# A graph layer in split fp32: one step of four of the loads with a single product multiplied whole, and a fourth slot for loads

## The chip, the cores and the metric

The kernel runs on one core of a Trainium2 chip. The metric is the device time of one execution in microseconds. The engines of the core are named as the profile names them: PE (matrix multiply, with its weight loads as PEld), DVE (vector), ACT (scalar), POOL (GpSimd), SP (it issues transfers). DMA moves data between the chip's main memory and its on-chip memory (SBUF); PSUM is the small memory into which PE writes.

## The reference

All data is fp32. `x` and `h` are 8192x128, `adj` is 8192x8192 (256 MiB), `W` is 128x128.

```python
x = layernorm(x + 0.9 * (adj @ x) + 0.1 * h)
A_hat = adj + eye(8192)
d = A_hat.sum(axis=1) ** -0.5
A_norm = d[:, None] * A_hat * d[None, :]
x = layernorm(x + (A_norm @ x) @ W.T + b)
```

There are two products with `adj`, and the second one needs the result of the first. The degrees come out of the first product, since a column of ones is carried in `x`. The second product is made as `adj @ u`, where `u` is the normalised, scaled `x` already multiplied by `W`.

## The kernel before

**Blocks and loads.** `adj` is cut into 16 rows of blocks (512 rows of the matrix each) and 8 groups of 1024 columns. One load is one row of blocks by one group: four quadrants of 512 KB, two issued by SP and two by ACT, 2.10 MB together. It lands in one of three slots of the tile `chunk` (`SLOTS = 3`, load k in slot k % 3). Each load is worked off in four steps (`SPL = 4`), and a step covers two tiles of 128 columns (`PAIR`).

**A step.** TensorE here gets fp32 precision from three products of a cheaper kind. DVE transposes a part of the slot in 32x32 blocks, in place or into the PSUM tile `a_ps` (`turn`). ACT rounds the result to `a_hi` (`make_hi`), and POOL, or DVE where the data stands in PSUM, subtracts `a_hi` and leaves the rest as `a_lo` (`make_lo`). PE then multiplies `a_hi` by the high and by the low half of x or u, and `a_lo` by the high half: six matmuls of 512 columns for one product. Every third step goes through PSUM (`to_psum`, `s % 3 == 2`), so that POOL, which can't read PSUM, has two steps of three.

**Two passes.** `plan` lists 200 loads. The first pass has 128: for each row of blocks all eight groups, multiplied with x. As soon as two rows of blocks are done, one group of u is known, and later rows multiply the same load with u as well: `row // 2` of the eight loads of a row carry both products (`with_x` and `with_u`, twelve matmuls a step), the others x alone. The second pass loads the 72 blocks again that couldn't be multiplied with u, and has u alone. It runs in 16 jobs, as pairs of a long and a short one with nine loads together (8 and 1, 8 and 1, 7 and 2, ... 5 and 4). There are 800 steps.

**Order.** Each engine's program is written out over a common slot number t. PE works on step t while DVE turns step t + 4, ACT makes `a_hi` of step t + 3 and POOL `a_lo` of step t + 2. `a_hi` has a ring of four buffers and `a_lo` one of three; each waits for the multiplications of its former user (`multiplied`). Load k is issued in slot `issue_slot(k)`, after the last step of load k - 3, when `wait_slot_free` sees it turned and its `a_lo` made. SP also waits for ACT's issue (`act_issues`). Between the steps lie the tails of the rows: copying out of PSUM, transposes on PE, layer norm on DVE, ACT and POOL, stores and fetches of 256 KB on SP's queue. Four such transfers belong to a row of the first pass, three to a job of the second. Before the first row the eight groups of x are loaded, shifted by POOL (`shift_x`) and split by ACT (`raise_x`) and DVE (`lower_x`).

**Room.** The split x (`x_hi`, `x_lo`) and seven of eight groups of the split u (`u_hi`, `u_lo`) stay in SBUF; the eighth takes the place of x's first group.

Of the kernel before, what the change touches and what calls it, by code (L numbers as in the profile page):

```python
# [3 lines left out]

# [39 lines left out]
def graph_resnorm_kernel(nc, x, adj, h, W, b, out):  # L44
# [33 lines left out]

    def to_psum(s):
        return s % 3 == 2  # L80

    def psum_steps(s):

        return (s + 0) // 3

    def sbuf_steps(s):
        return s - psum_steps(s)

    def issue_slot(k):
        return SPL * (k - SLOTS) + SPL - 1  # L90
# [5 lines left out]
    SCALE_H, MIX = -4, -3  # L96
    ADD2, BACK2, ROWS2, STATS2, DEVIATION2, INVERT2, SCALES2, NORMAL2, STORE2, FETCH2 = 1, 3, 4, 5, 6, 7, 8, 9, 13, 17
# [16 lines left out]
    with ctx:  # L114
# [9 lines left out]
        x_hi = sb("x_hi", [P, GROUPS * TILES, F], f32r)  # L124
        x_lo = sb("x_lo", [P, GROUPS * TILES, F], f32r)
        u_hi = sb("u_hi", [P, KEPT * TILES, F], f32r)
        u_lo = sb("u_lo", [P, KEPT * TILES, F], f32r)
        chunk = sb("chunk", [P, SLOTS, RB, QCOLS])
        a_hi = sb("a_hi", [P, HIS, RB, PAIR * Q], f32r)
# [28 lines left out]
        loaded = [sem(f"loaded{i}") for i in range(SLOTS)]  # L158
# [11 lines left out]
        xl_ready = sem("xl_ready")  # L170
        turned = sem("turned")
# [36 lines left out]
        def wait_slot_free(eng, k):  # L208

            past = SPL * (k + 1)  # L210
            eng.wait_ge(lo_pool, sbuf_steps(past))
            eng.wait_ge(turned, past)

# [5 lines left out]

        def load_quadrants(eng, k, quadrants):  # L220
            load = LOADS[k]
            for q in quadrants:
                col = load.group * GCOLS + q * QCOLS
                eng.dma_start(chunk[q * Q:(q + 1) * Q, k % SLOTS, :, :],  # L224
                              adj_d[load.row, :, :, col:col + QCOLS]).then_inc(loaded[k % SLOTS], 16)
# [3 lines left out]
        def a_view(s):  # L229

            col = s % SPL * PAIR * Q
            return chunk[:, s // SPL % SLOTS, :, col:col + PAIR * Q]
# [18 lines left out]
        def u_tiles(group):  # L251

            if group < KEPT:
                return u_hi[:, group * TILES:(group + 1) * TILES, :], u_lo[:, group * TILES:(group + 1) * TILES, :]
            return x_hi[:, 0:TILES, :], x_lo[:, 0:TILES, :]

        @block.sync
        def _(sp):
            def load_x(g):
                if g >= 2:  # L260
                    sp.wait_ge(xl_ready, g - 1)
                for q in range(QN):
                    sp.dma_start(x_raw(g)[q * Q:(q + 1) * Q, :, :], x_d[g, q]).then_inc(x_loaded[g % 2], 16)

            def fetch_rows(row):
                if row == 0:
                    sp.wait_ge(xl_ready, GROUPS)
                else:
# [40 lines left out]
            for t in range(SLOT0, SLOT1):  # L309
# [3 lines left out]
                for k in range(SLOTS, len(LOADS)):  # L313
                    if t == issue_slot(k):
                        wait_slot_free(sp, k - SLOTS)
# [23 lines left out]
        def _(pool):  # L339
# [8 lines left out]
            def make_lo(s):  # L348
                pool.wait_ge(hi_ready, s + 1)
                if s >= LOS:  # L350
                    pool.wait_ge(multiplied, s - LOS + 1)
                nc.gpsimd.tensor_tensor(a_lo[:, s % LOS, :, :], a_view(s), a_hi[:, s % HIS, :, :].bitcast(fp32),  # L352
                                        ALU.subtract).then_inc(lo_pool, 1)

# [37 lines left out]
            for t in range(SLOT0, SLOT1):  # L392
# [4 lines left out]
                if 0 <= s < STEPS and not to_psum(s):  # L397
                    make_lo(s)
                for row in first_at(t, MIX):
# [9 lines left out]
        def _(pe):  # L409
# [14 lines left out]
            def multiply_step(s, acc, begin, end, between):  # L424

                tile = s % SPL * PAIR
                pe.wait_ge(hi_ready, s + 1)
                for t in range(PAIR):
                    moving = a_hi[:, s % HIS, :, t * Q:(t + 1) * Q]
                    for (bank, high, low), first in zip(acc, begin):  # L430
# [4 lines left out]
                for t in range(PAIR):  # L435
                    moving = a_lo[:, s % LOS, :, t * Q:(t + 1) * Q]
                    for (bank, high, low), closes in zip(acc, end):
                        done = nc.tensor.matmul(bank[:, :], high[:, tile + t, :], moving, start=False,  # L438
                                                stop=closes and t == PAIR - 1)
                done.then_inc(multiplied, 1)  # L440

            def step(s):
                load = LOADS[s // SPL]
                acc, begin, end = [], [], []
                if s < PASS_STEPS:
# [5 lines left out]
                    tiles = slice(load.group * TILES, (load.group + 1) * TILES)  # L451
# [338 lines left out]
```

## Time and profile before

| | |
|---|---|
| time, median of 3 runs | 1772.84 us (1771.0 to 1773.11) |
| the profiled execution | 1776.85 us, span 1775.1 us |
| PE busy | 89% |
| DVE busy | 75% |
| POOL busy | 76% |
| ACT busy | 55% |
| DMA | 454.45 MB, mean 256 GB/s |
| mean granted clock of PE | 0.99 |

The span is what the profiler saw of the program on the core, and the profiled execution's own time lies 1.75 us above it. "Busy" is the share of the span in which the engine had an instruction under way. For PE it contains modelled ends of pipelined matmuls, so that it overstates slightly where there are gaps. The DMA share in a window is the mean over 16 engines of the time that their packets took; since packets overlap it can go above 1.

### The profile page before, as it was taken

What the parts mean: (1) busy time and instruction counts of PE and PEld (TensorE: products, weight loads), DVE (VectorE), ACT (ScalarE), POOL (GpSimd) and SP (SyncE); (2) the same over time, 40 slices, a digit from 0 to 9 for tenths busy, and PEclk for the clock granted to TensorE, in tenths of its full rate; (3) what the DMA queues carried; (4) which work ended last, traced back from release to release, by engine and by line L of the source; (5) the groups of instructions that cost most, each with busy time, mean ns of one, the idle gap of its engine ahead of it and who ended that gap; (6) DMA issues with size and microseconds to landing.
All of it is one profiled execution on the core that took longest, in us unless ns stands there. A gap on an engine that the chain in (4) does not pass through costs nothing.

```text
span 1775.1 us, 20072 instructions
## 1 busy us (share of the span) xinstructions
PE 1584.5 (89%) x6625; PEld 1183.8 (67%) x6625; DVE 1334.1 (75%) x1490; ACT 969.6 (55%) x1131; POOL 1347.1 (76%) x686
## 2 busy tenths in 40 slices
PE   2788899999999999999999999998788878888786
PEld 1465676777777777777777777776555555555554
DVE  3987888788787767676666665558879878889886
ACT  2565666566565455554445444446556556555554
POOL 3998888788887777677666656658777878788786
PEclk9999999999999999999999999999999999999998
DMA  8999999999999889788777876779999999999995
GB/s 208 268 275 288 300 286 294 266 265 288 265 281 261 249 238 271 218 235 246 209 208 203 240 205 191 217 198 281 274 287 277 288 291 282 286 299 279 285 287 154
DMA packets 466055, 454.45 MB, mean 256 GB/s; under 512 B 15136, under 2 KB 457760, under 8 KB 465952
## 3 DMA queue, kind: packets, MB, share of 16 engines
q1 hardware_dynamic: 254752, 243.44, 50.0%
q10 hardware_dynamic: 211200, 209.74, 41.1%
q8 instruction: 52, 0.85, 0.2%
q14 instruction: 51, 0.42, 0.1%
HBM read 440.53 MB, written 12.58 MB: 255 GB/s over the span
## 4 chain that ended last, share of the span: by engine, by line
PE 48%; DMA 18%; DVE 15%; issue 9%; POOL 6%; ACT 4%; ACTq 1%; SPq 0%; DVEq 0%; POOLq 0%
DMA chunk<-in_adj_dram 17%; PE acc_x L438 10%; PE acc_x L431 9%; PE acc_x L432 9%; DVE chunk L677 6%; PE acc_u L431 6%; PE acc_u L432 6%; PE acc_u L438 6%; POOL a_lo L352 5%; DVE a_lo L683 3%; DVE a_ps L677 3%; ACT a_hi L552 2%; ACT rowbuf L589 1%; DVE stats L698 1%; ACTq L224 1%
## 5 line engine op out<-in xcount | busy, mean ns | idle before, releaser
L352 POOL TENSOR_TENSOR a_lo<-chunk,a_hi 128x1024 fp32r<-128x1024 f32 x534 | 1274.9, 2405 | 392.7 <-PE acc_u L438 211.9
L552 ACT ACTIVATE a_hi<-chunk 128x1024 fp32r<-128x1024 f32 x534 | 565.3, 1059 | 560.7 <-DVE chunk L677 334.2
L677 DVE STREAM_TRANSPOSE chunk<-chunk 128x1024 f32<-128x1024 f32 x534 | 652.2, 1221 | 73.7 <-DMA chunk<-in_adj_dram 73.3
L683 DVE TENSOR_TENSOR a_lo<-a_ps,a_hi 128x1024 fp32r<-128x1024 f32 x266 | 323.5, 1216 | 278.5 <-PE acc_u L438 215.7
L431 PE MATMUL acc_x<-a_hi,x_hi 128*128 128x512 f32 x1152 | 465.5, 404 | 11.6 <-ACT a_hi L552 11.5
L438 PE MATMUL acc_x<-a_lo,x_hi 128*128 128x512 f32 x1152 | 425.0, 419 | 56.0 <-POOL a_lo L352 47.5
L432 PE MATMUL acc_x<-a_hi,x_lo 128*128 128x512 f32 x1152 | 462.3, 401 | 0.0
L552 ACT ACTIVATE a_hi<-a_ps 128x1024 fp32r<-128x1024 f32 x266 | 272.3, 1024 | 179.1 <-PE acc_u L438 100.8
L677 DVE STREAM_TRANSPOSE a_ps<-chunk 128x1024 f32<-128x1024 f32 x266 | 325.6, 1224 | 47.0 <-DMA chunk<-in_adj_dram 46.8
L438 PEld LDWEIGHTS acc_x<-a_lo,x_hi 128*128 128x128 f32 x1152 | 208.7, 190 | 146.2 <-POOL a_lo L352 86.6
L431 PEld LDWEIGHTS acc_x<-a_hi,x_hi 128*128 128x128 f32 x1152 | 218.8, 190 | 72.2 <-issue 13.3
L432 PEld LDWEIGHTS acc_x<-a_hi,x_lo 128*128 128x128 f32 x1152 | 218.7, 190 | 55.8
L438 PE MATMUL acc_x<-a_lo,u_hi 128*128 128x512 f32 x448 | 156.3, 431 | 56.5 <-POOL a_lo L352 51.6
L431 PE MATMUL acc_x<-a_hi,u_hi 128*128 128x512 f32 x448 | 183.4, 409 | 6.6 <-ACT a_hi L552 6.3
L432 PE MATMUL acc_x<-a_hi,u_lo 128*128 128x512 f32 x448 | 180.5, 403 | 0.0
L431 PE MATMUL acc_u<-a_hi,u_hi 128*128 128x512 f32 x448 | 180.1, 402 | 0.0
L432 PE MATMUL acc_u<-a_hi,u_lo 128*128 128x512 f32 x448 | 179.4, 400 | 0.0
L438 PE MATMUL acc_u<-a_lo,u_hi 128*128 128x512 f32 x448 | 179.0, 400 | 0.0
L438 PEld LDWEIGHTS acc_x<-a_lo,u_hi 128*128 128x128 f32 x448 | 76.4, 191 | 112.0 <-POOL a_lo L352 90.0
L431 PEld LDWEIGHTS acc_x<-a_hi,u_hi 128*128 128x128 f32 x448 | 85.6, 191 | 33.4 <-issue 9.8
L432 PEld LDWEIGHTS acc_x<-a_hi,u_lo 128*128 128x128 f32 x448 | 85.6, 191 | 21.4
L438 PEld LDWEIGHTS acc_u<-a_lo,u_hi 128*128 128x128 f32 x448 | 84.2, 188 | 23.1 <-issue 1.4
(54 smaller groups left out, 616.2 us busy)
## 6 DMA issues: line engine op xcount, KB each, us to landing
chunk<-in_adj_dram ACTq DMA_DIRECT2D x400, 512.0 KB, 8.6
chunk<-in_adj_dram SPq DMA_DIRECT2D x400, 512.0 KB, 8.1
rowbuf<-in_x_dram SPq DMA_DIRECT2D x32, 128.0 KB, 5.7
rowbuf<-in_L_gnn_h_dram SPq DMA_DIRECT2D x16, 256.0 KB, 9.2
rowbuf<-in_x_dram SPq DMA_DIRECT2D x16, 256.0 KB, 10.1
resid<-rowbuf SPq DMA_DIRECT2D x16, 256.0 KB, 8.1
part<-rowbuf SPq DMA_DIRECT2D x16, 256.0 KB, 8.8
rowbuf<-part SPq DMA_DIRECT2D x16, 256.0 KB, 7.7
```

Source lines behind the costliest of these rows:

```text
L224: eng.dma_start(chunk[q * Q:(q + 1) * Q, k % SLOTS, :, :], adj_d[load.row, :, :, col:col + QCOLS]).then_inc(loaded[k % SLOTS], 16)
L352: nc.gpsimd.tensor_tensor(a_lo[:, s % LOS, :, :], a_view(s), a_hi[:, s % HIS, :, :].bitcast(fp32), ALU.subtract).then_inc(lo_pool, 1)
L431: nc.tensor.matmul(bank[:, :], high[:, tile + t, :], moving, start=first and t == 0, stop=False)
L432: nc.tensor.matmul(bank[:, :], low[:, tile + t, :], moving, start=False, stop=False)
L438: done = nc.tensor.matmul(bank[:, :], high[:, tile + t, :], moving, start=False, stop=closes and t == PAIR - 1)
L552: nc.scalar.activation(a_hi[:, s % HIS, :, :], source, ACT.Copy).then_inc(hi_ready, 1)
L589: done = nc.scalar.activation(buffer[:, r * F:(r + 1) * F], buffer[:, r * F:(r + 1) * F], ACT.Identity, scale=rstd[:, n % 2, r:r + 1], bia ...
L677: nc.vector.transpose(to, a_view(s)).then_inc(turned, 1)
L683: nc.vector.tensor_tensor(a_lo[:, s % LOS, :, :], a_ps[:, :].rearrange("p (b k) -> p b k", k=PAIR * Q), a_hi[:, s % HIS, :, :].bitcast(fp3 ...
L698: done = nc.vector.bn_stats(stats[:, r, :], buffer[:, r * F:(r + 1) * F])
```

## The change

One step of four of certain loads (the first, `s % 4 == 0`) is no longer split. PE multiplies the transposed fp32 data straight from the slot by fp32 weights (`multiply_whole`: two fp32 matmuls of 512 columns in the place of six). ACT makes no `a_hi` for it and neither POOL nor DVE an `a_lo`. Such a step is one of a load with only one product, in rows 0 to 9 of the first pass (60 loads) or in the second pass (72 loads): 132 steps of 800. Of the 668 others 169 go through PSUM (before, 266 of 800), chosen so that DVE's share is one split step of five where a load has a whole step and one of three elsewhere.

The fp32 weights are new tiles: `x_whole`, which ACT copies out of each x group at the start (`raise_x`), and `u_whole`, which POOL puts together from the halves of u around the end of the first pass (`join_u`). They lie in the place of groups of u that aren't made yet and of x that are done with.

A fourth slot for loads lies there too: `chunk_early` for loads 0 to 71 (up to the end of row 8), `chunk_late` from load 127 to the end, the whole second pass. In between there are three, as before. A slot with a whole step is free only when that step is multiplied as well.

```diff
+    DIRECT_ROWS = 10
+    def direct(s):
+        load = LOADS[s // SPL]
+        return s % SPL == 0 and not (load.with_x and load.with_u) and (load.row < DIRECT_ROWS or not load.with_x)
+    for s in SPLIT:
+        owed += 3 if direct(s - s % SPL) else 5
+        if owed >= 15:
+            PSUM.add(s)
+            owed -= 15
...
+    EARLY, LATE = SLOTS, SLOTS + 1
+    EARLY_LOADS, LATE_LOADS = 9 * GROUPS, BLOCKS * GROUPS - 1
+    LATE_FREE = SPL * (BLOCKS * GROUPS - 4)
...
+        slots = [*range(SLOTS), *[EARLY] * (k < EARLY_LOADS), *[LATE] * (k >= LATE_LOADS)]
+        users = [max([i for i in range(k) if slot_of[i] == slot], default=-1) for slot in slots]
+        user, slot = min(zip(users, slots))
...
+    JOIN_U = [U_WHOLE_FREE + 4 + 3 * group for group in range(KEPT)] + [PASS_STEPS - 1 + U_LOW[0] + 1]
...
             eng.wait_ge(lo_pool, sbuf_steps(past))
             eng.wait_ge(turned, past)
+            if direct(SPL * k):
+                eng.wait_ge(multiplied, SPL * k + 1)
...
+            def join_u(group):
+                pool.wait_ge(ul_ready, 2 * group + 1)
+                if group == 0:
+                    pool.wait_ge(multiplied, U_WHOLE_FREE)
+                high, low = u_tiles(group)
+                nc.gpsimd.tensor_tensor(u_whole[:, group, :, :], high[:, 0:PAIR, :].bitcast(fp32),
+                                        low[:, 0:PAIR, :].bitcast(fp32), ALU.add).then_inc(uw_ready, 1)
...
+            def multiply_whole(s, acc, begin, between):
+                (bank, _, _, whole), = acc
+                pe.wait_ge(turned, s + 1)
+                for t in range(PAIR):
+                    done = nc.tensor.matmul(bank[:, :], whole[:, t, :], a_view(s)[:, :, t * Q:(t + 1) * Q],
+                                            start=begin[0] and t == 0, stop=False)
+                done.then_inc(multiplied, 1)
+                between()
...
-                nc.scalar.activation(x_hi[:, g * TILES:(g + 1) * TILES, :], x_raw(g), ACT.Copy).then_inc(xh_ready, 1)
+                nc.scalar.activation(xs[:, g, 0, :, :], x_raw(g), ACT.Copy).then_inc(xh_ready, 1)
+                nc.scalar.activation(x_whole[:, g, :, :], x_raw(g)[:, 0:PAIR, :], ACT.Copy).then_inc(xw_ready, 1)
```

In the order of the instructions, PE's first steps show the edit. Before, steps 0 and 1 of row 0 read (L431 and L432 multiply `a_hi`, L438 `a_lo`):

```order
L431 MATMUL acc_x<-a_hi,x_hi 128x512
L432 MATMUL acc_x<-a_hi,x_lo 128x512
L431 MATMUL acc_x<-a_hi,x_hi 128x512
L432 MATMUL acc_x<-a_hi,x_lo 128x512
L438 MATMUL acc_x<-a_lo,x_hi 128x512 x2
L431 MATMUL acc_x<-a_hi,x_hi 128x512
L432 MATMUL acc_x<-a_hi,x_lo 128x512
```

Now the same place on PE reads (`xs` holds both halves of x; L516, L517 and L523 are the old L431, L432 and L438):

```order
L532 MATMUL acc_x<-chunk,x_whole 128x512 x2
L516 MATMUL acc_x<-a_hi,xs 128x512
L517 MATMUL acc_x<-a_hi,xs 128x512
L516 MATMUL acc_x<-a_hi,xs 128x512
L517 MATMUL acc_x<-a_hi,xs 128x512
L523 MATMUL acc_x<-a_lo,xs 128x512 x2
```

Six matmuls of step 0 have become two, which read the slot itself, and step 1 is as it was.

The second place is ACT at the start, which issues half of each load. Before, the fourth load is issued after six roundings, when the first slot is free (L545 rounds x, L552 is `make_hi`, L224 a pair of quadrants):

```order
L545 ACTIVATE x_hi<-rowbuf 128x1024 x2
L552 ACTIVATE a_hi<-chunk 128x1024 x2
L552 ACTIVATE a_hi<-a_ps 128x1024
L545 ACTIVATE x_hi<-rowbuf 128x1024
L552 ACTIVATE a_hi<-chunk 128x1024 x2
L552 ACTIVATE a_hi<-a_ps 128x1024
L552 ACTIVATE a_hi<-chunk 128x1024
L224 DMA chunk<-in_adj_dram 32x16x256 x2
```

Now (L645 rounds x, L646 copies the fp32 part, L652 is `make_hi`, L287 a pair of quadrants):

```order
L645 ACTIVATE xs<-rowbuf 128x1024
L646 ACTIVATE x_whole_49<-rowbuf 128x256
L652 ACTIVATE a_hi<-chunk 128x1024 x2
L287 DMA chunk_early_50<-in_adj_dram 32x16x256 x2
L645 ACTIVATE xs<-rowbuf 128x1024
L646 ACTIVATE x_whole_49<-rowbuf 128x256
L652 ACTIVATE a_hi<-chunk 128x1024 x2
L652 ACTIVATE a_hi<-a_ps 128x1024
L287 DMA chunk<-in_adj_dram 32x16x256 x2
```

The fourth load has moved up to a place after two of step 0 to 3's roundings, and the fifth stands about where the fourth stood; from here on every load is issued one load earlier, relative to the steps.

## Rows read from the trace of the kernel before

**Rows 1.** The page, part 1, and the DMA line of part 2.
```profile
PE 1584.5 (89%) x6625; PEld 1183.8 (67%) x6625; DVE 1334.1 (75%) x1490; ACT 969.6 (55%) x1131; POOL 1347.1 (76%) x686
...
DMA  8999999999999889788777876779999999999995
```

**Rows 2.** Windows of the first pass: rows 1 to 7, then 11 to 15.
```profile
core 0: us, PE busy (x) PEld busy (x) DVE busy (x) ACT busy (x) POOL busy (x), PEclk, DMA share, GB/s
106.29:170.57 64.28, 52.03 (x202) 35.57 (x202) 52.09 (x55) 38.76 (x48) 54.01 (x28) 1.00 1.04 284
170.57:231.46 60.89, 55.69 (x254) 41.81 (x255) 52.47 (x56) 39.69 (x49) 53.06 (x28) 1.00 1.03 288
231.46:292.03 60.57, 56.55 (x228) 42.26 (x226) 50.70 (x54) 38.90 (x48) 53.96 (x29) 0.97 1.06 301
292.03:358.83 66.80, 63.00 (x285) 47.41 (x284) 52.95 (x57) 40.06 (x49) 53.41 (x28) 1.00 0.94 269
358.83:422.37 63.54, 60.18 (x252) 45.90 (x251) 51.22 (x54) 38.87 (x47) 53.85 (x28) 1.00 0.97 274
422.37:489.99 67.62, 66.91 (x305) 51.72 (x304) 52.81 (x57) 39.78 (x49) 54.32 (x29) 1.00 0.97 273
489.99:554.81 64.82, 64.82 (x276) 50.53 (x275) 52.14 (x55) 38.70 (x48) 53.20 (x28) 1.00 0.99 276
...
775.98:1194.37 418.39, 418.39 (x1820) 329.22 (x1819) 257.58 (x272) 198.09 (x236) 270.94 (x138) 1.00 0.75 214
```

**Rows 3.** Windows of the second pass: seven pairs, the last pair, one pair.
```profile
1194.37:1698.22 503.85, 412.66 (x1618) 285.73 (x1616) 427.63 (x532) 291.57 (x333) 406.27 (x200) 0.99 1.02 285
1698.22:1765.54 67.32, 54.79 (x208) 39.28 (x208) 54.05 (x71) 36.78 (x42) 53.26 (x27) 0.95 0.83 235
1555.61:1627.14 71.53, 58.46 (x227) 39.80 (x225) 61.10 (x77) 41.11 (x47) 58.74 (x29) 1.00 1.03 292
```

**Rows 4.** Windows of 7.5 us in the second pass.
```profile
1302.50:1310.00 7.50, 5.27 (x20) 3.60 (x20) 3.95 (x4) 2.45 (x3) 5.75 (x3) 1.00 1.10 299
1340.00:1347.50 7.50, 5.46 (x22) 3.54 (x22) 7.39 (x18) 4.00 (x5) 4.12 (x2) 1.00 0.73 194
```

**Rows 5.** The waits of 1225 to 1760 us.
```profile
DVE chunk L677 <- DMA chunk<-in_adj_dram: 39.4, 24, 4.1
DVE a_ps L677 <- DMA chunk<-in_adj_dram: 29.6, 14, 3.7
```

**Rows 6.** Windows near the start.
```profile
35.00:40.00 5.00, 1.73 (x4) 1.44 (x5) 2.96 (x2) 2.95 (x3) 4.94 (x4) 0.54 0.00 1
50.00:100.00 50.00, 37.35 (x141) 26.98 (x142) 44.10 (x36) 28.11 (x28) 49.76 (x26) 0.97 1.02 266
```

**Rows 7.** Timeline of POOL near the start: start, us, what.
```profile
33.86 1.88 POOL L344 TENSOR_TENSOR rowbuf<-rowbuf 128x1016 f32<-128x1016 f32 x1 [4.72 <-DMA rowbuf<-in_x_dram]
...
35.87 8.01 POOL L352 TENSOR_TENSOR a_lo<-chunk,a_hi 128x1024 fp32r<-128x1024 f32 x3
```

**Rows 8.** Groups of instructions by line: busy us, mean ns, idle before.
```profile
L352 POOL TENSOR_TENSOR a_lo<-chunk,a_hi 128x1024 fp32r<-128x1024 f32 x534 | 1274.9, 2405 | 392.7 <-PE acc_u L438 211.9 <-ACT a_hi L552 145.8 <-PE acc_x L438 34.2
L677 DVE STREAM_TRANSPOSE chunk<-chunk 128x1024 f32<-128x1024 f32 x534 | 652.2, 1221 | 73.7 <-DMA chunk<-in_adj_dram 73.3
L683 DVE TENSOR_TENSOR a_lo<-a_ps,a_hi 128x1024 fp32r<-128x1024 f32 x266 | 323.5, 1216 | 278.5 <-PE acc_u L438 215.7 <-PE acc_x L438 34.4 <-ACT a_hi L552 27.6
```

**Rows 9.** Timeline of PE weight loads in the first pass.
```profile
878.79 0.43 PEld L495 LDWEIGHTS acc_u<-rowbuf,w_t 128*128 128x128 f32 x2
879.46 0.19 PEld L438 LDWEIGHTS acc_x<-a_lo,x_hi 128*128 128x128 f32 x1 [0.24 <-issue]
879.88 0.19 PEld L438 LDWEIGHTS acc_u<-a_lo,u_hi 128*128 128x128 f32 x1 [0.24 <-issue]
880.12 0.19 PEld L438 LDWEIGHTS acc_x<-a_lo,x_hi 128*128 128x128 f32 x1
```

**Rows 10.** The page, part 6: loads of adj.
```profile
chunk<-in_adj_dram ACTq DMA_DIRECT2D x400, 512.0 KB, 8.6
```

More of the change, by code:

```diff
@@ L3 @@
 from contextlib import ExitStack
+from itertools import accumulate
 class Load:
@@ L156, in graph_resnorm_kernel @@
         aux = pb("aux", [P, ROWS])
-        loaded = [sem(f"loaded{i}") for i in range(SLOTS)]
+        loaded = [sem(f"loaded{i}") for i in range(SLOTS + 2)]
         x_loaded = [sem(f"x_loaded{i}") for i in range(2)]
@@ L170, in graph_resnorm_kernel @@
         xl_ready = sem("xl_ready")
+        xw_ready = sem("xw_ready")
+        uw_ready = sem("uw_ready")
         turned = sem("turned")
@@ L223, in load_quadrants @@
                 col = load.group * GCOLS + q * QCOLS
-                eng.dma_start(chunk[q * Q:(q + 1) * Q, k % SLOTS, :, :],
-                              adj_d[load.row, :, :, col:col + QCOLS]).then_inc(loaded[k % SLOTS], 16)
+                eng.dma_start(slot_view(k)[q * Q:(q + 1) * Q, :, :],
+                              adj_d[load.row, :, :, col:col + QCOLS]).then_inc(loaded[slot_of[k]], 16)
         SP_QUADRANTS, ACT_QUADRANTS = (0, 1), (2, 3)
@@ L231, in a_view, with hi_view, lo_view, wait_ring @@
             col = s % SPL * PAIR * Q
-            return chunk[:, s // SPL % SLOTS, :, col:col + PAIR * Q]
+            return slot_view(s // SPL)[:, :, col:col + PAIR * Q]
+        def hi_view(s):
+            return a_hi[:, split_steps(s) % HIS, :, :]
+        def lo_view(s):
+            return a_lo[:, split_steps(s) % LOS, :, :]
+        def wait_ring(eng, s, depth):
+            if split_steps(s) >= depth:
+                eng.wait_ge(multiplied, SPLIT[split_steps(s) - depth] + 1)
         def x_raw(g):
@@ L396, in _ @@
                 s = t + LEAD_LO
-                if 0 <= s < STEPS and not to_psum(s):
+                if 0 <= s < STEPS and not to_psum(s) and not direct(s):
                     make_lo(s)
+                for group in range(GROUPS):
+                    if t == JOIN_U[group]:
+                        join_u(group)
                 for row in first_at(t, MIX):
@@ L435, in multiply_step @@
                 for t in range(PAIR):
-                    moving = a_lo[:, s % LOS, :, t * Q:(t + 1) * Q]
-                    for (bank, high, low), closes in zip(acc, end):
+                    moving = lo_view(s)[:, :, t * Q:(t + 1) * Q]
+                    for (bank, high, low, _), closes in zip(acc, end):
                         done = nc.tensor.matmul(bank[:, :], high[:, tile + t, :], moving, start=False,
@@ L450, in step @@
                         pe.wait_ge(xl_ready, load.group + 1)
-                    tiles = slice(load.group * TILES, (load.group + 1) * TILES)
-                    acc.append((acc_x[load.row % 2], x_hi[:, tiles, :], x_lo[:, tiles, :]))
+                        pe.wait_ge(xw_ready, load.group + 1)
+                    acc.append((acc_x[load.row % 2], xs[:, load.group, 0, :, :], xs[:, load.group, 1, :, :],
+                                x_whole[:, load.group, :, :]))
                     begin.append(s == job.begin)
@@ L459, in step @@
                             pe.wait_ge(ul_ready, 2 * (load.group + 1))
-                        acc.append((acc_u[load.row % 2], *u_tiles(load.group)))
+                        acc.append((acc_u[load.row % 2], *u_tiles(load.group), None))
                         begin.append(s == job.first_u)
@@ L627, in _ @@
                         raise_x(g)
-                if 0 <= t + LEAD_HI < STEPS:
+                if 0 <= t + LEAD_HI < STEPS and not direct(t + LEAD_HI):
                     make_hi(t + LEAD_HI)
                 for k in range(SLOTS, len(LOADS)):
-                    if t == issue_slot(k):
-                        wait_slot_free(act, k - SLOTS)
+                    if t == issue_at[k]:
+                        wait_place(act, k)
                         act.sem_inc(act_issues, 1)
```

101 lines of the change are left out of this document (67 added, 34 removed).

## The prediction

> **What bounds the kernel now.** I read the page first, then windows cut at the ends of rows (the starts of L564 in the first pass and of L728 in the second), then the waits. The page alone says "PE" [rows 1], but its DMA line is full at both ends and lower in the middle, so there are two regimes. In rows 11 to 15 PE is busy 418.39 of 418.39 us and the DMA share is 0.75 [rows 2]: TensorE is the bound there, and rows 6 and 7 are at or within 1% of it. In the second pass PE is busy 82% of the time and the DMA share is 1.02 at 285 GB/s [rows 3]; rows 1 to 3 look the same, at 284 to 301 GB/s. These stages are near the bound of the transfers, but not on it: the best long window has 301 GB/s at a share of 1.06 (row 3, 60.57 us) [rows 2], a short one 299 at 1.10, while another falls to 194 at 0.73 [rows 4]. In that one DVE is busy 7.39 of 7.50 us: it works off the tail of a short job, the slots come free late, and the transfers run dry. The waits say the same: DVE waits for a load at 24 + 14 = 38 of the 72 loads of the second pass, 69 us together [rows 5]. At the other 34 the load had landed and the compute engines were late. So neither side is the bound alone; they take turns, and three slots are too few to cover the change-overs.
>
> **What the change does, part by part.**
>
> *Work per pair of jobs in the second pass.* A pair has nine loads, 36 steps, nine of them whole now. POOL's `a_lo` falls from 192 to 173 in the pass (counted from the two step lists), 2.4 a pair at 2.405 us [rows 8]: 5.7 us less. DVE's falls from 96 to 43, 6.6 a pair at 1.216 us [rows 8]: 8 us less. ACT loses nine roundings. In the window of one pair, busy times of 58.74 (POOL), 61.10 (DVE) and 41.11 (ACT) in 71.53 us [rows 3] become 53, 53 and some 32.
>
> *The fp32 matmul on PE.* The kernel already has one with 512 columns, L495. It shows as two records. Each weight load starts as the matmul before it starts, so the distance of two loads is the time of a matmul: 879.46 to 879.88 is 0.42 us for the second record of L495, 879.88 to 880.12 is 0.24 us for the cheaper kind [rows 9]. One fp32 matmul is 0.85 us, a whole step 1.70 us against 6 x 0.237 = 1.42 us: PE pays 0.28 us more, 2.5 us a pair, from 58.46 to 61 us. It becomes the busiest compute engine, 8 us under the transfers (below).
> The Trainium skill (FP8 and Floating Point Precision, TensorE Precision Notes) says that true fp32 takes four passes through the array. With this kernel's spacing of the cheaper matmuls that would be an estimated 0.95 us a matmul and 0.47 us more a step, 8.5 us in place of the 5 us taken for rows 6 to 9 below; the row decides.
>
> *Transfers in the second pass.* The bytes are unchanged. The seven pairs up to 1698.22 us moved 503.85 us x 285 GB/s = 143.6 MB [rows 3]. With four slots one more load (4 x 512 KB = 2.10 MB [rows 10]) can be there when the pass begins, since rows 10 to 15 leave the transfers a share of 0.75; 141.5 MB stay. The rate lies between 292 (a calm pair [rows 3]) and 301 (row 3 [rows 2]); I take the middle, 296, as each engine now has at least 10% of slack and a fourth load lies ahead, some 7 us of cover against a tail of a few us on DVE. 141.5 / 296 = 478 us, 26 us less. At 301 it would be 34 less. The last pair (67.32 us at 235 GB/s, with a tail of compute in it) gives 2, at most 4. Sum: **-28 us**, to -38.
>
> *Rows 1 to 3.* Eight loads and four transfers of 256 KB are 17.8 MB, 60.2 us at 296 and 59.2 us at 301, against 64.28, 60.89 and 60.57 us [rows 2]. PE needs less (row 2: 55.69 busy + 7 x 0.28 = 57.7 us). **-5 us**, to -8.
>
> *Rows 4 and 5.* PE was busy 63.00 of 66.80 and 60.18 of 63.54 us. Six whole steps each add 1.7, giving floors of 64.7 and 61.9. PE is idle here only while single loads wait for data between double ones, which the fourth slot helps. I take **-2 us** of the 3.7 that the floors allow.
>
> *Rows 6 to 9.* PE is the bound and stays so: 5 + 5 + 4 + 4 = 18 whole steps x 0.28 = **+5 us**. Nothing hides this.
>
> *Row 0.* POOL is busy 49.76 of 50 us from 50 to 100 us [rows 6] and is the bound there, with an `a_lo` taking 8.01 / 3 = 2.67 us [rows 7]. It makes 20 of them in place of 22, but one of the 22 lay before its wait for x until 33.86 us [rows 7] and cost nothing. The transfers, idle from 35 to 40 us [rows 6], now carry the fourth load there. It stands on SP's queue ahead of the x load that asks for a slot later, and POOL gets that x no sooner or later by more than one load. One `a_lo` gives **-3 us**, a range of 0 to -6.
>
> *Priced at nothing.* Eight copies to `x_whole` (a quarter of the columns of a rounding each) lie on ACT, which has idle time at the start. Eight joins on POOL, a quarter of 2.405 us each, fall in row 15 and the first job, where POOL is busy 65% [rows 2]; were they on the path, 5 us. The new wait of a slot for its whole step is for the first of the slot's four steps, past when the last `a_lo` is made. A PE step that waits only for `turned` comes earlier, not later. Rows 10 to 15 keep their steps, slots and time.
>
> **Sum.** -28 - 5 - 2 + 5 - 3 = -33 us on the profiled 1776.85 us: 1744. The median lies 4 us under the profiled execution, so 1740 us, 1.9% faster. With all gains at their ceilings the sum is -38 - 8 - 4 + 5 - 6 = -51: 1722.
>
> **Rivals.**
> - *Half of it.* The dips in the rate come not from engine time but from SP's queue (it stands behind stores and fetches in the tails) or from chains of waits that a lighter load doesn't shorten. For it: the tails stay as they are. Against: the dip in [rows 4] has DVE full. Half of the -38 of gains: 1772.84 - 19 + 5 = 1759 us.
> - *The transfers are already full.* A share of 1.02 may be all that there is. Against: 301 GB/s for 60 us [rows 2]. Then only the extra load (2.10 MB at 285, 7 us) stands against the 5 us of rows 6 to 9: 1771 us, no change.
> - *The transfers aren't capped at 301.* Then the compute engines decide. The busiest was at 61.1 of 71.5 us a pair; now 61 on PE, with fewer waits, say 65 us: 8 x (71.4 - 65) = -51, with the rest 1717 us. A window of 7.5 us at 299 with share 1.10 and idle engines [rows 4] speaks against it.
> The Trainium skill (DMA: Bandwidth & Descriptors, Where 436 GB/s comes from) puts the memory's limit per core near 358 GB/s, at which an estimated 57 us would carry a pair; no window here comes near it over tens of us.
> - *Slower: fp32 from the slot costs twice L495.* L495 streams a small tile that nothing writes to; here PE reads a slot beside running transfers, with a stride. At 1.70 us a matmul a whole step is 3.4 us, 2.0 more than before. A second-pass pair would need 58.5 + 18 = 76 us of PE, 5 over its present 71.4: +40 us. Rows 6 to 9 give +36, rows 2 to 5 some +35: near 1880 us. It decides from about 1.2 us a matmul: a pair's PE time (58.5 + 9 x 0.98 = 67.3 us) with its usual gaps then takes the gain of the second pass away, and rows 6 to 9 lose 18. The stride speaks for nothing yet, since L431 reads its ring in the same pattern at full pace.
>
> **How the numbers follow.** Forecast 0.62, half 0.14, already full 0.09, uncapped 0.07, dearer fp32 0.08. 0.2% (3.5 us) is about what a measurement of this kernel can tell from no change. Faster: 0.62 + 0.14 + 0.07 and a little of "already full", 0.84; same 0.07; slower 0.09. The range leaves out the dear fp32 and nearly all of "already full": 1718 to 1766 us. The forecast's own range is 1722 to 1752.
>
> **What would show it.** Windows by pair in the second pass of 68 to 70 us, with a share of 1.06 or more and 295 to 301 GB/s. DVE waiting for the load at most of the 72 loads, not 38. L532 as 528 records, 0.42 us apart. Rows 6 to 9 longer by 1.1 to 1.4 us each, rows 10 to 15 the same. A load on its way at 35 to 40 us. I would be wrong if the share stayed at 1.02 with DVE waiting at nearly every load (already full), or if PE's busy time in a pair passed 65 us.

## The result and the profile after

The changed kernel takes 1715.67 us (median of four runs, 1709.3 to 1738.77) against 1771.92 us for the kernel before on the same chip; the ratio is 0.967 (95% interval 0.965 to 0.969). The forecast was 1740 us with a range from 1718: the direction was right, the gain of 56 us lies 2 us outside the range. The run of 1738.77 us is more than 1.5% above the fastest, and such runs are left out of this ratio and of all times, ranges and ratios of the experiments below.

The profiled execution took 1716.04 us, with a span of 1714.2. The page of the changed kernel, part 1 and the DMA line of part 2 (compare [rows 1]):

```profile
PE 1593.8 (93%) x6361; PEld 1144.4 (67%) x6361; DVE 1217.6 (71%) x1393; ACT 838.9 (49%) x1007; POOL 1265.9 (74%) x659
...
DMA  9999999999998878788777876799999999999995
```

PE has fewer instructions and a little more work, all others have less. The windows of the same rows of the first pass (row 1, rows 2 and 3, row 4, row 6, rows 11 to 15; compare [rows 2]):

```profile
core 0: us, PE busy (x) PEld busy (x) DVE busy (x) ACT busy (x) POOL busy (x), PEclk, DMA share, GB/s
102.58:157.69 55.11, 50.79 (x185) 34.58 (x184) 41.73 (x47) 30.12 (x39) 47.94 (x26) 0.96 1.11 322
157.69:215.92 58.23, 58.23 (x244) 40.95 (x244) 48.13 (x53) 32.61 (x42) 49.39 (x27) 0.98 1.11 316
215.92:271.16 55.24, 55.24 (x213) 39.11 (x212) 44.12 (x49) 31.23 (x39) 49.30 (x26) 1.00 1.11 319
271.16:334.42 63.26, 63.14 (x271) 45.54 (x270) 49.02 (x54) 33.78 (x43) 50.55 (x26) 1.00 1.06 294
395.28:463.60 68.32, 68.32 (x297) 50.49 (x296) 47.94 (x52) 35.10 (x44) 50.52 (x26) 1.00 0.94 267
753.81:1171.21 417.40, 417.40 (x1815) 328.46 (x1814) 258.08 (x273) 197.19 (x234) 274.87 (x144) 1.00 0.78 221
```

And of the second pass, the seven pairs, the last pair, and one pair (compare [rows 3]):

```profile
1171.21:1636.82 465.61, 414.45 (x1492) 271.02 (x1491) 371.31 (x485) 228.14 (x269) 364.53 (x184) 0.98 1.10 304
1636.82:1704.73 67.91, 56.80 (x196) 34.05 (x194) 47.10 (x66) 29.16 (x34) 48.89 (x25) 1.00 0.90 221
1368.15:1433.95 65.80, 58.40 (x207) 38.30 (x206) 52.58 (x70) 31.95 (x38) 49.74 (x24) 0.97 1.11 311
```

What to see: the DMA share stands at 1.10 or 1.11 in rows 1 to 3 and in the seven pairs, where it was 1.02 to 1.06. At that share the transfers bring 316 to 322 GB/s in rows 1 to 3 and 304 in the second pass, more than the 301 that the prediction took for the cap. PE's gaps in rows 2 and 3 are gone (58.23 busy of 58.23 us), and DVE waits for a load only three times in these two rows (us in total, times, longest):

```profile
DVE chunk L780 <- DMA chunk<-in_adj_dram: 2.7, 3, 1.7
```

So in rows 2 and 3 PE sets the time although the share is at its top. In the second pass PE has gaps (414.45 busy of 465.61 us), and the transfers are the bound.

The time by stage, from such windows, before and after, beside the forecast:

| stage | before us | after us | change | forecast |
|---|---|---|---|---|
| to the end of row 0 | 106.29 | 102.58 | -3.7 | -3 |
| rows 1 to 3 | 185.74 | 168.58 | -17.2 | -5 |
| rows 4 and 5 | 130.34 | 124.12 | -6.2 | -2 |
| rows 6 to 9 | 275.28 | 280.20 | +4.9 | +5 |
| rows 10 to 15 | 496.72 | 495.73 | -1.0 | 0 |
| second pass | 571.17 | 533.52 | -37.7 | -28 |

The remaining 0.1 us lies behind the last job. The profiled executions are 60.8 us apart, the medians 56, since the profiled execution before was the slower by 5 us. Two stages carry most of the error: rows 1 to 3 (12 us) and the second pass (10 us). Rows 4 and 5 add 4.

### The profile page after: what moved, and what is told of

The parts are those of the page before. It is cut to its first block, busy times and chain, and to the rows that moved or that the text cites. A ratio compares the mean times of both kernels' runs of the same rounds, so it can differ in the third digit from the quotient of the medians.

```text
span 1714.2 us, 19276 instructions
## 1 busy us (share of the span) xinstructions
PE 1593.8 (93%) x6361; PEld 1144.4 (67%) x6361; DVE 1217.6 (71%) x1393; ACT 838.9 (49%) x1007; POOL 1265.9 (74%) x659
## 4 chain that ended last, share of the span: by engine, by line
PE 66%; POOL 12%; DMA 9%; issue 8%; DVE 2%; ACT 1%; SPq 1%; ACTq 0%; POOLq 0%; DVEq 0%
PE acc_x L523 13%; PE acc_x L516 13%; PE acc_x L517 12%; POOL a_lo L426 11%; PE acc_x L532 7%; PE acc_u L516 6%; PE acc_u L517 6%; PE acc_u L523 6%; DMA chunk<-in_adj_dram 3%; DMA out_dram<-rowbuf 3%; DMA chunk_late<-in_adj_dram 2%; PE aux L604 1%; DVE chunk L780 1%; PE acc_u L595 1%; DMA w_raw<-in_L_gnn_W_dram 1%
## 5 line engine op out<-in xcount | busy, mean ns | idle before, releaser
L426 POOL TENSOR_TENSOR a_lo<-chunk,a_hi 128x1024 fp32r<-128x1024 f32 x411 | 980.1, 2401 | 347.1 <-PE acc_u L523 179.1
L652 ACT ACTIVATE a_hi<-chunk 128x1024 fp32r<-128x1024 f32 x411 | 435.2, 1059 | 483.9 <-DVE chunk L780 205.9
L516 PE MATMUL acc_x<-a_hi,xs 128*128 128x512 f32 x1000 | 432.1, 432 | 3.8 <-ACT a_hi L652 3.6
L523 PE MATMUL acc_x<-a_lo,xs 128*128 128x512 f32 x1000 | 370.1, 415 | 35.1 <-POOL a_lo L426 31.2
L517 PE MATMUL acc_x<-a_hi,xs 128*128 128x512 f32 x1000 | 400.4, 400 | 0.0
L652 ACT ACTIVATE a_hi<-a_ps 128x1024 fp32r<-128x1024 f32 x169 | 172.8, 1023 | 165.6 <-PE acc_u L523 78.3
L523 PEld LDWEIGHTS acc_x<-a_lo,xs 128*128 128x128 f32 x1000 | 182.9, 189 | 103.0 <-POOL a_lo L426 50.3
L516 PEld LDWEIGHTS acc_x<-a_hi,xs 128*128 128x128 f32 x1000 | 189.6, 190 | 71.4 <-issue 15.2
L517 PEld LDWEIGHTS acc_x<-a_hi,xs 128*128 128x128 f32 x1000 | 189.3, 189 | 62.4 <-issue 17.5
L516 PE MATMUL acc_u<-a_hi,us 128*128 128x512 f32 x448 | 180.1, 402 | 0.0
L517 PE MATMUL acc_u<-a_hi,us 128*128 128x512 f32 x448 | 179.4, 400 | 0.0
L523 PE MATMUL acc_u<-a_lo,us 128*128 128x512 f32 x448 | 179.0, 400 | 0.0
L780 DVE STREAM_TRANSPOSE a_ps<-chunk 128x1024 f32<-128x1024 f32 x135 | 164.7, 1220 | 0.1
L516 PE MATMUL acc_x<-a_hi,us 128*128 128x512 f32 x336 | 156.2, 465 | 1.2 <-ACT a_hi L652 1.2
L523 PE MATMUL acc_x<-a_lo,us 128*128 128x512 f32 x336 | 115.0, 424 | 25.9 <-POOL a_lo L426 25.0
L517 PE MATMUL acc_x<-a_hi,us 128*128 128x512 f32 x336 | 135.8, 404 | 0.0
L532 PE MATMUL acc_x<-chunk,x_whole 128*128 128x512 f32 x208 | 101.2, 610 | 7.4 <-DVE chunk L780 7.4
L532 PE MATMUL acc_x<-chunk,u_whole 128*128 128x512 f32 x216 | 103.2, 600 | 4.3 <-DVE chunk L780 4.3
```

Of the source, the lines that this page charges most:

```text
L426: nc.gpsimd.tensor_tensor(lo_view(s), a_view(s), hi_view(s).bitcast(fp32), ALU.subtract).then_inc(lo_pool, 1)
L517: nc.tensor.matmul(bank[:, :], low[:, tile + t, :], moving, start=False, stop=False)
L532: done = nc.tensor.matmul(bank[:, :], whole[:, t, :], a_view(s)[:, :, t * Q:(t + 1) * Q], start=begin[0] and t == 0, stop=False)
L652: nc.scalar.activation(hi_view(s), source, ACT.Copy).then_inc(hi_ready, 1)
L780: nc.vector.transpose(to, a_view(s)).then_inc(turned, 1)
```

## Experiments

The theories: **A**, cover: the fourth slot keeps the transfers from running dry. **B**, work: the lighter steps did it. Later **G**, queues: the rate of full transfers depends on how SP's and ACT's queues share the work, with the rivals that the order of the loads (D), the amount asked for (E), the engines' traffic in SBUF (I) or the kind of the small transfers (J) set it. C, F and H are said in the expectations that name them.

### The two parts apart

`slots_only`: no step is whole, and the copies, joins and their waits are gone.

```diff
-        return s % SPL == 0 and not (load.with_x and load.with_u) and (load.row < DIRECT_ROWS or not load.with_x)
+        return False
...
```

> The fourth slot alone; every step is split as before (no whole steps, no fp32 copies, no joins). Theory A (cover: the transfers ran dry only because three slots don't bridge the tails of the jobs): the second pass falls from 571 to about 545 us, as DVE still needs 61 us a pair, rows 1 to 5 by some 17 us, rows 6 to 9 not at all; about 1725 us. Theory B (work: the lighter steps of DVE and POOL brought the gain, the slot adds little): 1755 us or more.

Measured: 1729.5 us, ratio 0.976 (0.971 to 0.981).

`whole_only`: three slots throughout.

```diff
-        slots = [*range(SLOTS), *[EARLY] * (k < EARLY_LOADS), *[LATE] * (k >= LATE_LOADS)]
+        slots = [*range(SLOTS)]
...
```

> The whole steps alone, with three slots all through. Theory A (cover): DVE is 8 us lighter a pair but each job's tail still makes slots free late, so about half of the gain, near 1748 us, with a DMA share of 1.05 in the second pass. Theory B (work): most of the gain, about 1722 us, with a share of 1.10.

Measured: 1752.8 us, ratio 0.987 (0.986 to 0.989). Both come out within 5 us of theory A's numbers, and theory B's fall. The product of the two ratios is 0.963, so the two gains nearly add up. Windows of the seven pairs, first of the fourth slot alone (its profile is of the slowest of four runs, 1743.6 us):

```profile
1183.77:1661.22 477.45, 407.99 (x1617) 291.77 (x1616) 426.15 (x531) 291.96 (x333) 405.55 (x200) 0.98 1.09 299
```

then of the whole steps alone:

```profile
1185.78:1678.48 492.70, 419.57 (x1494) 264.69 (x1492) 373.29 (x485) 228.21 (x269) 365.44 (x184) 0.99 1.04 290
```

The slot lifts the share to 1.09 although DVE is as busy as before (426 us); taking 54 us from DVE lifts it to 1.04 only. What filled the transfers of the second pass is mainly the cover.

In rows 1 to 5 it is the other way round. They took 316.1 us before, 307.6 with the slot alone, 303.1 with the whole steps alone and 292.7 with both. For the slot alone theory A had expected 17 us there, and got 8.5.

### Where whole steps pay

`rows6` and `rows2` change one number (`DIRECT_ROWS` 10 to 6 and to 2).

> The changed kernel with whole steps only in rows 0 to 5 of the first pass and in the second pass. Theory A (PE is the bound in rows 6 to 9 and a whole step costs it 0.30 us): 18 whole steps less give 5 us, about 1710 us against 1715.7. Rival (the whole steps relieve POOL or DVE there as well): no change, 1715 us.

Measured: two runs count, 1711.0 and 1726.6 us, too few for a ratio; 1710 was expected. In the profile, which is of the slower of the two, the row times are as expected, the second pass isn't. Windows of `rows6`, rows 6 to 9 and one pair of the second pass:

```profile
395.66:670.52 274.86, 274.74 (x1210) 215.01 (x1208) 207.35 (x220) 157.79 (x190) 215.56 (x110) 1.00 0.90 253
...
1571.23:1648.60 77.37, 59.01 (x202) 36.77 (x201) 54.11 (x72) 31.23 (x36) 51.02 (x26) 0.98 1.11 263
```

Rows 6 to 9 take 274.9 us in the place of 280.2: the 5 us are there. But a pair of the second pass, in which nothing differs, took 77.4 us at a share of 1.11 and 263 GB/s. Full transfers had no fixed rate.

> The changed kernel with whole steps only in rows 0 and 1 and in the second pass. Theory A (with four slots PE is the bound from row 2 on): 44 whole steps less at 0.30 us give 13 us, about 1702 us. Rival (without whole steps POOL, with some 55 us of work in a row of 57, or the transfers bind in rows 2 to 5): rows 2 to 5 stay as they are, and it comes out at 1710 us like the variant with rows 0 to 5, or above.

Measured: 1728.7 us, ratio 0.974 (0.970 to 0.979): theory A fell here. The rival's time holds ("or above"), but the rows did not stay as they were. Rows 2 to 5 of `rows2`:

```profile
157.32:406.84 249.52, 234.73 (x1020) 177.99 (x1019) 205.75 (x219) 157.24 (x189) 216.19 (x110) 1.00 1.03 290
```

They take 249.5 us against 237.6 with whole steps, though PE has less to do. What PE waits for there, in the same stretch:

```profile
PE acc_u L595 <- ACT rowbuf L698: 5.4, 4, 1.4
PE aux L587 <- ACT rowbuf L682: 4.8, 4, 1.9
PE acc_x L523 <- POOL a_lo L426: 4.6, 13, 1.0
```

These 14.8 us, all of PE's idle time, are waits for the tail work on ACT and for POOL; in the changed kernel PE's waits of this kind in these rows come to 0.2 us. A whole step costs PE 0.3 us and takes away a rounding and a subtraction, and that keeps ACT and POOL ahead. The expected gain of 13 us was wrong in its sign for rows 2 to 5 (+12 us) and right for rows 6 to 9 (274.9 us).

Both kernels once more, on one chip:

> The changed kernel once more, beside the next kernel on the same chip. Theory A (the saturated transfers have a rate of their own that differs from execution to execution, at a share of 1.11): times between 1709 and 1740 us, with the same row times in rows 6 to 15 and other rates in the second pass. Rival (the first result's spread was a slower state of the core): rows 6 to 15 differ too.

Measured: 1712.8 us (1711.0 to 1723.9, four runs), ratio 0.966 (0.963 to 0.969), with rows 6 to 15 to 0.1 us as in the first profile. Between the two profiles rows 1 to 3 differ (172.0 us against 168.6) and so does the second pass (527.7 against 533.5): the scatter lies where the DMA share is at its top.

> Whole steps in rows 0 to 5 and in the second pass only, once more and with more rounds. Theory A (18 whole steps on a bound PE cost 5 us): 5 us under the run of the changed kernel beside it, a ratio of 0.997. Rival: no difference.

Measured: 1727.7 us (1710.1 to 1730.8, five runs), ratio 0.974 (0.972 to 0.977): 15 us above the run beside it, where 5 us less were expected, and the two intervals don't touch. Rows 6 to 9 again took 274.9 us in the profile, which is of the fastest run, 1710.1 us. So the 5 us are there in the rows, and most executions lose more elsewhere. The profile of `rows6` has the loss in the second pass; why leaving out whole steps in the first pass should bring it isn't shown.

### What sets the rate of full transfers

Kernels that issue the 200 loads and, behind them, 4.2 MB of zeros to the output, and nothing else. Each load is issued when the load four (or two) before it has landed:

```python
        def load_quadrants(eng, k, quadrants):
            load = LOADS[k]
            if k >= DEPTH:
                eng.wait_ge(loaded[k % DEPTH], 16 * QN * (k // DEPTH))
            for q in quadrants:
                col = load.group * GCOLS + q * QCOLS
                eng.dma_start(chunk[q * Q:(q + 1) * Q, k % DEPTH, :, :],
                              adj_d[load.row, :, :, col:col + QCOLS]).then_inc(loaded[k % DEPTH], 16)
```

> Only the 200 loads of adj in their order, each issued when the load four before it has landed, with all computation and all other transfers left out but the writing of the output (zeros). Theory C (the rate in the first pass, 316 to 322 GB/s, and in the second, 300 to 311, differ because the engines' work and the small transfers slow the loads): a flat 320 GB/s or more from the first load to the last, 1320 us or less. Rival D (the rate depends on which loads are read in which order): 320 GB/s in the first 128 loads and some 305 in the last 72. Had the cap of 301 GB/s of the prediction been the transfers' own, it would be 1395 us.

Measured: 1233.3 us. The windows of both halves (columns: length, DVE and POOL busy, PEclk, DMA share, GB/s):

```profile
0.00:600.00 600.00, 0.48 (x1) 0.20 (x4) 1.00 1.10 345
600.00:1200.00 600.00, 0.00 (x0) 0.00 (x0) 1.00 1.10 347
```

347 GB/s, flat, in both passes' order: rival D falls, and 301 was no cap of the transfers.

> The same with two loads under way at most. Theory E (the rate in the kernel before was low because too little was asked for at a time): 5 to 10% under the rate with four. Rival F (two loads of 2.1 MB, 512 packets for each of the 16 engines, fill them as well as four do): the same rate.

Measured: 1324.9 us. The same windows:

```profile
0.00:600.00 600.00, 0.48 (x1) 0.20 (x4) 1.00 1.10 342
600.00:1200.00 600.00, 0.00 (x0) 0.00 (x0) 1.00 1.11 305
```

The first half is as rival F says: two loads under way brought nearly as much as four (by the page they are some 270 packets for each DMA engine, not 512). The second half shows that the rate can fall by a ninth with the share unmoved. The mean, 320 GB/s against 344 with four loads under way, is within theory E's 5 to 10%, but neither E nor F foresaw the fall in the middle. E is not out: with four under way the rate stayed, with two it did not.

`loads_one_queue` has SP issue all four quadrants:

```diff
-                load_quadrants(sp, k, (0, 1))
+                load_quadrants(sp, k, (0, 1, 2, 3))
```

> Only the 200 loads, four under way, all four quadrants of each issued by SP on its one queue (computation and all other transfers but the writing of zeros to the output left out). Theory G (the rate depends on both queues being at work, since the quadrants of SP and those of ACT lie in different halves of the partitions): one quadrant at a time, 200 to 230 GB/s, some 1900 us. Rival H (the 16 engines are the limit whatever the queue): 347 GB/s as with two queues, 1233 us.

Measured: 2012.7 us, theory G's number. The windows:

```profile
0.00:600.00 600.00, 0.48 (x1) 0.20 (x4) 1.00 1.13 211
600.00:1200.00 600.00, 0.00 (x0) 0.00 (x0) 1.00 1.13 212
```

The DMA engines are "busy" at 1.13 and bring 212 GB/s. The share adds up the times of the packets, and the packets took longer. By the pages, 430848 packets took 112.3% of 16 times 2002.9 us here, 84 ns each, and 109.6% of 16 times 1230.6 us with two queues, 50 ns each. The second queue is worth 135 GB/s. SP's quadrants and ACT's lie in different halves of the partitions, and one queue also takes them one after the other; whether it is the queue or the place wasn't told apart.

`loads_tails` adds a small transfer on SP's queue after every second load:

```diff
+                if k % 2 == 1:
+                    n = k // 2
+                    if n >= 2:
+                        sp.wait_ge(small[n % 2], 16 * (n // 2))
+                    if n % 2 == 0:
+                        sp.dma_start(rowbuf[:, 0, :].rearrange("p (r f) -> p r f", f=F), x_v[n % BLOCKS]).then_inc(small[0], 16)
+                    else:
+                        sp.dma_start(resid[n % BLOCKS], rowbuf[:, 1, :].rearrange("p (r f) -> p r f", f=F)).then_inc(small[1], 16)
```

> The 200 loads on both queues, four under way, and in addition one transfer of 256 KB (alternately a fetch of x rows and a store of a residual) on SP's queue after every second load, as the tails of the rows have them; computation left out. Theory G (the small transfers put SP's queue behind ACT's, and the rate falls while only one works): 300 to 320 GB/s, 1400 us. Rival H: the bytes alone, 436 MB at 345 GB/s, 1270 us.

Measured: 1539.5 us, 292 GB/s: more than G foresaw. 26 MB more cost 306 us, where their bytes are worth 76 us at 345 GB/s. SP also waits before each small transfer until the last of its kind has landed, so the edit adds waits as well as bytes to its queue.

`loads_tails_even` puts the 50 stores on ACT's queue and leaves the 50 fetches on SP's:

> As the run with the loads and 100 small transfers, but the 50 fetches of x rows on SP's queue and the 50 stores of residuals on ACT's (computation left out as there). Theory G (what costs is the unequal burden of the two queues): 320 to 345 GB/s in the place of 292, 1300 to 1400 us against 1540. Rival J (the small transfers cost by their kind, rows of 512 bytes or writes among the reads): 1540 us again.

Measured: 1452.8 us. Two windows of its halves:

```profile
0.00:600.00 600.00, 0.97 (x2) 0.20 (x4) 1.00 1.10 329
600.00:1200.00 600.00, 0.00 (x0) 0.00 (x0) 1.00 1.11 304
```

87 us came back by moving half of the small transfers, and their waits, to the other queue, so J alone is out. But it is 53 us over G's upper number, and some of that cost is still there.

`loads_busy` runs all engines beside the loads, on tiles of their own:

```python
                load_quadrants(act, k, (2, 3))
                for i in range(4):
...
                    nc.scalar.activation(dst[:, 0 + m % 2, :], src[:, 0, :], ACT.Copy).then_inc(act_done, 1)
...
                nc.gpsimd.tensor_tensor(dst[:, 2 + i % 2, :], src[:, 0, :], src[:, 1, :], ALU.subtract).then_inc(pool_done, 1)
...
                nc.tensor.matmul(acc[i % 4][:, :], mv_r[:, 0:P], mv_r[:, 512:1024], start=True, stop=True).then_inc(pe_done, 1)
...
                nc.vector.transpose(dst[:, 4 + i % 2, :], src[:, 0, :]).then_inc(dve_done, 1)
```

> The 200 loads on both queues, four under way, while DVE transposes, ACT copies, POOL subtracts and PE multiplies private tiles without pause, each about as much as in the kernel; the work of the layer is left out. Theory I (the engines' traffic in SBUF slows the loads): a rate of 305 to 325 GB/s, 1330 us. Rival G (only the queues matter): 347 GB/s, 1235 us.

Measured: 1368.0 us. Windows (columns as in the first group of this section):

```profile
0.00:500.00 500.00, 495.32 (x2172) 409.96 (x2173) 498.68 (x443) 322.78 (x330) 496.59 (x214) 1.00 1.10 344
...
1100.00:1300.00 200.00, 18.52 (x82) 15.02 (x80) 0.00 (x0) 105.17 (x109) 40.76 (x18) 0.56 1.12 283
```

The total alone would have spoken for theory I. The windows speak against it: 344 GB/s with PE, DVE and POOL busy to 99%, and 283 later, with DVE idle and PE nearly so. The engines' traffic isn't it. What the rate lost from about 500 us on did not come back; that it is something between the two queues is a guess that no run here tests.

### The queues in the kernel itself

`store_act` takes the 16 stores of the output from SP's queue to ACT's, right behind the normalisation that ACT does itself:

```diff
-                for j in second_at(t, STORE2):
-                    store_rows(j)
...
+                for j in second_at(t, NORMAL2 + 1):
+                    act.wait_ge(normal_ready, BLOCKS + j + 1)
+                    act.dma_start(out_v[SECOND[j].row], rows_of(rows_buffer(j))).then_inc(out_stored[j % 2], 16)
```

> The changed kernel with the 16 stores of the second pass issued by ACT, one slot after its normalisation, in the place of SP four slots after. Theory G (an even load of the queues keeps the rate up): 305 to 320 GB/s in the second pass in the place of 300 to 311, 5 to 15 us less, about 1706 us. Rival (the stores are too small to matter): no difference to the changed kernel, 1711 to 1718 us.

Measured: 1693.9 us (1689.6 to 1696.6), ratio 0.954 (0.952 to 0.956): 12 us below the expectation, 4.2 MB moved from one queue to the other. The seven pairs:

```profile
1172.96:1616.71 443.75, 405.51 (x1488) 265.03 (x1487) 371.59 (x484) 226.48 (x268) 365.32 (x184) 1.00 1.10 321
```

321 GB/s at a share of 1.10, where the changed kernel has 304 at 1.10, and the five runs lie within 7 us, where those of `after_again` lie within 13. SP's own waits for stores go down too. In the changed kernel:

```profile
SPq L370 <- DMA out_dram<-rowbuf: 89.3, 14, 9.8
SPq L375 <- ACT rowbuf L689: 32.2, 2, 16.3
```

With the stores on ACT:

```profile
SPq L370 <- DMA out_dram<-rowbuf: 20.7, 13, 3.9
```

While SP waits it issues no load, so two things moved at once: the bytes, and SP's waits for stores. Which of them brought the rate up wasn't told apart. (One more wait of 37.2 us, at the end, stands behind SP's last issue.)

`store_act_rows6` adds `DIRECT_ROWS = 6`:

> Stores of the second pass on ACT's queue, and whole steps only in rows 0 to 5 and in the second pass. Theory A (18 whole steps on a bound PE cost 5 us) with theory G (the even queues take the scatter of the second pass away, which hid this before): 1688.5 us, 5 us under the 1693.9 of the stores on ACT alone.

Measured: 1681.6 us (1680.0 to 1688.8), ratio 0.948 (0.945 to 0.950), 12 us under `store_act` (on another chip) where 5 were expected. Rows 6 to 9 give the 5.3 us (274.9 against 280.2 us); the rest is the second pass, 502.8 us against 506.3, and the difference of two sets of runs.

`even_queues` is `store_act_rows6`, and ACT also stores the partial products of the first pass:

```diff
+                for row in first_at(t, PART + 1):
+                    act.wait_ge(part_ready, row + 1)
+                    act.dma_start(part[row], feat).then_inc(part_stored, 16)
```

> As the kernel before in this list, and the 16 stores of the partial products of the first pass go from SP's queue to ACT's as well. Theory G: rows 1 to 3 go from 308 to 322 GB/s towards 330 and lose 1 us each as far as PE lets them; 1686 us. Rival (PE is the bound there from row 2 on): no change against the kernel before in this list.

Measured: 1684.0 us, ratio 0.948 (0.945 to 0.950): no change, as its rival says. In rows 2 and 3 PE is busy for all of their 58.0 and 55.2 us.

`before_store_act` is the kernel before with the stores on ACT and nothing else:

> The kernel before with nothing changed but the 16 stores of the second pass on ACT's queue: three slots, no whole steps. Theory G and A together (the second pass of the kernel before was held by slots that come free late as well as by uneven queues): part of the gain only, 285 GB/s become 292, 12 us less, 1760 us. Rival (the compute engines, DVE at 61 of 71 us a pair, hold it): no change, 1773 us.

Measured: 1770.1 us, ratio 0.998 (0.996 to 0.9995), 4 us, nearer to the rival than to theory G and A. With three slots the same move is worth 4 us, though it takes away SP's waits for stores there as well (30.6 us in the kernel before); with four slots it is worth 22. In this kernel the move paid only once the transfers were full.

## Why the prediction was right in direction and too small

- **Two regimes, slots too few.** Right. The share rose to 1.10 in the second pass, and the slot alone brought 45 us, the whole steps alone 22. In rows 1 to 5 the whole steps did more.
- **The fp32 matmul at 0.85 us.** Right: L532 shows 528 records. The weight loads of the changed kernel:

```profile
1265.10 0.19 PEld L532 LDWEIGHTS acc_x<-chunk,u_whole 128*128 128x128 f32 x1 [0.24 <-issue]
1265.53 0.19 PEld L532 LDWEIGHTS acc_x<-chunk,u_whole 128*128 128x128 f32 x1 [0.24 <-issue]
1265.96 0.19 PEld L516 LDWEIGHTS acc_x<-a_hi,us 128*128 128x128 f32 x1 [0.24 <-issue]
1266.39 0.19 PEld L517 LDWEIGHTS acc_x<-a_hi,us 128*128 128x128 f32 x1 [0.24 <-issue]
```

A record takes 0.43 us, a whole step 1.72. Rows 6 to 9 paid 4.9 us for 18 of them. The 0.95 us a matmul estimated from the Trainium skill's four passes (FP8 and Floating Point Precision, TensorE Precision Notes) at the spacing of the cheaper kind is more than the trace shows, 0.86 us. The rival "dearer fp32" is out.
- **Failed: "The rate lies between 292 ... and 301 ...; I take the middle, 296".** This term of the sum is the error. The seven pairs ran at 304 GB/s and gained 12 us more than at 296, and rows 1 to 3 ran at 316 to 322 and gained 12 us more than forecast. The cap of 301 was the best average of a long window at a share of 1.06, which wasn't full yet; in proportion to the share it would have been 315 at 1.11. The one window at a full share in the rows had 299 at 1.10 [rows 4], and the prediction read it as support. It was none: at 1.10 to 1.11 one pair of jobs or another ran at anything from 263 GB/s (`rows6`) to 331 (`even_queues`), so no row of the kernel before could give the number. Loads alone reach 347.
- **The second pass at a ceiling of -38 us.** It reached this ceiling: 465.61 us x 304 GB/s are the predicted 141.5 MB, at 304 in the place of 296 (-38 us against -26 for the seven pairs), while the last pair gained nothing (67.91 after 67.32 us), where 2 had been taken. A rate 3 GB/s above the assumed ceiling came together with this miss, so that the sum ends near the ceiling by chance.
- **Rows 4 and 5, -2.** Right in sign, wrong in its cause and too small: -6.2 us. The step "PE is idle here only while single loads wait for data between double ones" failed. In these rows of the kernel before PE waited for ACT's tail work and for POOL, 5.3 of its 7.2 idle us:

```profile
PE acc_u L495 <- ACT rowbuf L598: 2.7, 2, 1.3
PE acc_x L438 <- POOL a_lo L352: 2.6, 5, 1.2
```

  The fourth slot alone brought 1.3 us here, the whole steps alone 4.4. The floors (64.7 and 61.9 us) were passed (63.26 and 60.86), as PE's busy time hardly rose (63.00 to 63.14 in row 4); that the busy time before contained modelled ends is a likely reason, not a shown one.
- **Row 0, joins and copies.** Right in number: row 0 is 3.7 us shorter, a transfer is on its way at 35 to 40 us (218 GB/s), and eight joins of 0.73 us were hidden; row 15 even became 1 us shorter. The cause given for row 0, one `a_lo` less, isn't shown: its end came at 107.1 us with the whole steps alone and at 104.9 with the slot alone, against 106.3 before, and in eight profiles of kernels that are the same up to there it lies between 101.3 and 103.9.
- **The rivals.** "Half of it" and "already full" are out by their times. But a part of the first one's cause was real: with its stores taken away from SP's queue (`store_act`) the second pass gained another 27 us. "Not capped at 301" comes nearest by its time (1717 us) and is right on the cap, but not on its mechanism: in the second pass the transfers stayed the bound at 1.11, and the compute engines did not take over (PE 58.40 of 65.80 us in a pair).
- **A check that misled.** I wrote that DVE would wait at most of the 72 loads. It waits at 34, for 93 us together, in the changed kernel's 1171 to 1705 us:

```profile
DVE chunk L780 <- DMA chunk<-in_adj_dram: 72.8, 26, 6.5
...
DVE chunk_late L780 <- DMA chunk_late<-in_adj_dram: 20.0, 8, 5.4
```

Fewer waits than before [rows 5], each longer. So the count of waits says little about how full the transfers are; the total time rose with the share, from 69 to 93 us.

Open: why the rate of two evenly loaded queues falls from 347 to about 300 and stays there (`loads_depth2`, `loads_busy`, `loads_tails_even`). It isn't the order of the loads alone nor the engines' traffic, and unequal queues make it worse. Whether the amount asked for plays a part (four under way held the rate in `loads_depth4`, but not in `loads_busy`), and what else it needs, wasn't settled.

## What to carry to other kernels

The average over a long window at a share below the top is no ceiling: 301 GB/s at 1.06 was passed by 316 to 322. Nor does a share at its top give the rate, or say that the transfers are the bound: compare GB/s at equal share, look at what each issuing queue carries, and see whether anything waits for a load. Where slots come free late, a slot more can bring more than lighter steps (the second pass), and where ACT and POOL hold PE up it is the other way round (rows 4 and 5). An expensive instruction that saves others' work pays where those others are waited for (rows 2 to 5), and costs its full price where only PE is (rows 6 to 9). That was seen in the rows; in the whole time it came out only with the stores on ACT's queue.

## What the runs showed of the hardware

- The same loads came at 212 GB/s from one queue and at 347 from two, in quadrants of 512 KB to 32 partitions with rows of 1 KB. The busy share was 1.13 and 1.10. The Trainium skill (Trainium Kernel Development and Optimization, Key Constraints) says that issuing from several engines only saves the sequencer's issue time; here the measurement differs, and it decides.
- 347 GB/s for loads with rows of 1 KB is 3% under the 358 GB/s that the Trainium skill gives as a core's share of the memory (DMA: Bandwidth & Descriptors, Where 436 GB/s comes from). The prediction had set this figure aside because no window of the kernel came near it.
- Moving 4.2 MB of stores to the other queue, and with them SP's waits, changed the seven pairs from 304 to 321 GB/s. The best version here, `store_act_rows6`, takes 1681.6 us, 5.2% under the kernel before.
- Stages with full transfers scatter between executions of one kernel: the five runs of `rows6_again` lie 21 us apart, while rows 6 to 15 of the changed kernel agree to 0.1 us in two profiles. A difference of 5 us is read from windows there, not from the whole time.
